# Reordering score reductions, result copies, transposes and the output projection in a fused attention kernel

## The diff under test

Four things change. The causal scores for the maxima with 384 and 512 keys come in a unit's first two steps, the cross ones in the next four, and the causal ones with 256 and 128 keys last. The result copies of both types go from ScalarE to VectorE, ahead of that step's reductions. The result transposes come ahead of the step's value products. The output projection and its residual go from steps 5 and 7 of the batch's first unit to steps 3 and 4 of its second, where the statistics are now made in halves; the rows that follow go to its last two steps, and the router from step 5 to 7 of the third unit. The step that takes the row maxima to rows goes from step 1 to step 0.

```diff
+        A_ORDER = [(0, 2), (0, 3), (1, 0), (1, 1), (1, 2), (1, 3), (0, 1), (0, 0)]
         def a_unit(k):
-            y, r = (1, k) if k < 8 else (0, k - 8)
-            qt, pair = (r // 2 if y else QT - 1 - r // 2), r % 2
-            return y, qt, pair, (SEQ if y else P * (qt + 1))
+            y, qt = A_ORDER[k // 2]
+            return y, qt, k % 2, (SEQ if y else P * (qt + 1))
...
# ScalarE
-                        if v == 1 and g > 0:
-                            exponentials(b, g, v, lambda: copy_o(b, g - 1, 0))
...
-                        elif v == 5:
-                            exponentials(b, g, v, lambda: copy_o(b, g, 1))
-                        else:
-                            exponentials(b, g, v)
-                        if v == 1 and not (last and g == G - 1):
+                        exponentials(b, g, v)
+                        if v == 0 and not (last and g == G - 1):
                             high_rows(b, G * b + g + 1, (g + 1) % 2, "max", g)
...
# VectorE
+            def copy_o(b, g, y):
+                u = G * b + g
+                dve.wait_ge(av_done, AV0 + 8 * u + (4 if y else 8))
...
+                dve.tensor_copy(osb[:, y], ps[:, O_BANK]).then_inc(o_copied, 1)
...
-                        if not (last and g >= 2):
-                            unit_max(G * b + g + 2, g % 2, 2 * v)
-                            unit_max(G * b + g + 2, g % 2, 2 * v + 1)
-                        if v == 1 and not (last and g == G - 1):
-                            middle_rows(G * b + g + 1, (g + 1) % 2)
                         if v == 2 and g > 0:
                             normalize(G * b + g - 1, 0, job(b, "y", g - 1, 0))
                         elif v == 2 and not first:
                             normalize(G * b - 1, 0, job(b, "prev", "y"))
+                        if v == 1 and (g or not first):
+                            copy_o(b if g else b - 1, (g - 1) % G, 0)
+                        if v == 5:
+                            copy_o(b, g, 1)
                         if v == 6:
                             normalize(G * b + g, 1, job(b, "y", g, 1))
-                        if not first and g == 0 and v in (5, 7):
-                            residual(b, (v - 5) // 2)
-                        if not first and (g, v) == (1, 3):
-                            second_stats(b)
-                        if not first and g == 2 and v < 2:
-                            second_rows(b, v)
+                        if not (last and g >= 2):
+                            unit_max(G * b + g + 2, g % 2, 2 * v)
+                            unit_max(G * b + g + 2, g % 2, 2 * v + 1)
+                        if v == 0 and not (last and g == G - 1):
+                            middle_rows(G * b + g + 1, (g + 1) % 2)
+                        if not first and g == 1 and v in (3, 4):
+                            residual(b, v - 3)
+                            second_stats(b, v - 3)
+                        if not first and g == 1 and v >= 6:
+                            second_rows(b, v - 6)
...
# TensorE, in a step: between the scores of heads 1 and 2
+                        if v == 2 and g > 0:
+                            o_to_rows(G * b + g - 1, 0, job(b, "y", g - 1, 0))
+                        elif v == 2 and not first:
+                            o_to_rows(G * b - 1, 0, job(b, "prev", "y"))
+                        if v == 6:
+                            o_to_rows(G * b + g, 1, job(b, "y", g, 1))
                         if v >= 2:
                             times_values(b, g, v - 2)
...
# after the scores of head 3
                         key_scores(b, g, v, 3)
+                        if v == 0 and not (last and g == G - 1):
+                            max_to_rows(G * b + g + 1, (g + 1) % 2, job(b, "max", g))
+                        if not first and g == 0:
+                            if v in (3, 4):
+                                y_to_columns(b, v - 3)
+                        if not first and g == 1 and v in (3, 4):
+                            project_out(b, v - 3)
+                        if not first and g == 2:
+                            if v in (3, 4):
+                                normed_to_columns(b, v - 3)
+                            if v == 7:
+                                router(b)
                         if not (last and g >= 2):
                             score_unit(G * b + g + 2, ahead_b, ahead_g, 2 * v, (1,))
                             score_unit(G * b + g + 2, ahead_b, ahead_g, 2 * v + 1, (0,))
-                        if v == 1 and not (last and g == G - 1):
-                            max_to_rows(G * b + g + 1, (g + 1) % 2, job(b, "max", g))
-                        if v == 2 and g > 0:
-                            o_to_rows(G * b + g - 1, 0, job(b, "y", g - 1, 0))
...
-                        if not first and g == 0:
...
-                            if v in (5, 7):
-                                project_out(b, (v - 5) // 2)
```

More of the change, by code:

```diff
@@ L342, in b_bank @@
             return B_BANK + h % 2, 2
+        A_ORDER = [(0, 2), (0, 3), (1, 0), (1, 1), (1, 2), (1, 3), (0, 1), (0, 0)]
         def a_unit(k):
-            y, r = (1, k) if k < 8 else (0, k - 8)
-            qt, pair = (r // 2 if y else QT - 1 - r // 2), r % 2
-            return y, qt, pair, (SEQ if y else P * (qt + 1))
-        JOBS = [("max", 0), ("prev", "y"), ("prev", "yt0"), ("prev", "yt1"), ("prev", "z0"), ("y", 0, 1), ("prev", "z1"),
-                ("max", 1), ("y", 0, 0), ("y", 1, 1),
-                ("max", 2), ("y", 1, 0), ("prev", "rt0"), ("prev", "rt1"), ("prev", "logits"), ("y", 2, 1),
+            y, qt = A_ORDER[k // 2]
+            return y, qt, k % 2, (SEQ if y else P * (qt + 1))
+        JOBS = [("max", 0), ("prev", "y"), ("prev", "yt0"), ("prev", "yt1"), ("y", 0, 1),
+                ("max", 1), ("y", 0, 0), ("prev", "z0"), ("prev", "z1"), ("y", 1, 1),
+                ("max", 2), ("y", 1, 0), ("prev", "rt0"), ("prev", "rt1"), ("y", 2, 1), ("prev", "logits"),
                 ("max", 3), ("y", 2, 0), ("y", 3, 1)]
@@ L495, in _ @@
             act.dma_start(wg_sb[:], Wg.rearrange("(k p) n -> p k n", p=P)).then_inc(late_in, 16)
-            for s, n in ((exp_done, EXP0), (o_copied, OC0), (xT_ready, XT0), (hT_ready, HT0)):
+            for s, n in ((exp_done, EXP0), (xT_ready, XT0), (hT_ready, HT0)):
                 act.sem_inc(s, n)
@@ L552, in _, with exponentials @@
             act.activation(tanh_g[:], gates_g, ACT.Tanh).then_inc(tanh_ready, 1)
-            def exponentials(b, g, v, before_last=None):
+            def exponentials(b, g, v):
                 y, j, q0 = key_tile(v)
@@ L560, in exponentials @@
                 for h in range(G):
-                    if h == G - 1 and before_last:
-                        before_last()
                     act.wait_ge(b_scores, 4 * step + h + 1)
@@ L565, in exponentials @@
                                    scale=SCALE).then_inc(exp_done, 1)
[L567 to L579, removed]
             def columns_out(b, name):
@@ L599, in attention_batch @@
                     for v in range(8):
-                        if v == 1 and g > 0:
-                            exponentials(b, g, v, lambda: copy_o(b, g - 1, 0))
-                        elif v == 1 and not first:
-                            exponentials(b, g, v, lambda: copy_o(b - 1, G - 1, 0))
-                        elif v == 5:
-                            exponentials(b, g, v, lambda: copy_o(b, g, 1))
-                        else:
-                            exponentials(b, g, v)
-                        if v == 1 and not (last and g == G - 1):
+                        exponentials(b, g, v)
+                        if v == 0 and not (last and g == G - 1):
                             high_rows(b, G * b + g + 1, (g + 1) % 2, "max", g)
@@ L612, in attention_batch @@
                             columns_out(b, ("yt" if g == 0 else "rt") + str(v - 3))
-                        if not first and (g, v) == (2, 5):
+                        if not first and (g, v) == (2, 7):
                             router_exp(b)
@@ L619, in _ @@
             attention_batch(BATCH - 1, False, True)
-            copy_o(BATCH - 1, G - 1, 0)
             def shared_tanh(i):
@@ L687, in _ @@
             dve.memset(minus_half[:], -0.5).then_inc(rstd_const, 1)
-            for s, n in ((a_maxed, AMAX0), (misc_free, MISC0), (hid_ready, HID0), (yout_ready, YO0)):
+            for s, n in ((o_copied, OC0), (a_maxed, AMAX0), (misc_free, MISC0), (hid_ready, HID0), (yout_ready, YO0)):
                 dve.sem_inc(s, n)
@@ L747, in middle_rows @@
                 dve.sem_inc(misc_free, 1)
+            def copy_o(b, g, y):
+                u = G * b + g
+                dve.wait_ge(av_done, AV0 + 8 * u + (4 if y else 8))
+                if isinstance(u, int) and (u, y) == (0, 1):
+                    dve.wait_ge(split_low, NSPLIT * BATCH)
+                    for r in range(SPLIT_RING):
```

(31 more changed lines are left out.)

## The program it belongs to

```python
att  = where(causal, q @ k.T * scale, -inf);  y  = softmax(att)  @ v
attc = qc @ kc.T * scale;                     y += softmax(attc) @ vc
x = x + tanh(g_xattn) * (y @ Wp + bp)
xn = layernorm(x)
out = x + tanh(g_ffn) * (shared(xn) + sum_of_two_experts(xn)) / 3
```

## Where the time went without the edit

| | |
|---|---|
| time, median of 3 (lowest to highest) | 809.92 us (809.11 to 809.94) |
| the profiled execution: its time, its span | 808.95 us, 807.2 us |
| TensorE (PE) busy, share of the span | 765.6 us, 95% |
| VectorE (DVE) busy | 424.9 us, 53% |
| ScalarE (ACT) busy | 393.7 us, 49% |
| GpSimd (POOL) busy | 236.8 us, 29% |
| chain that ended last | PE 79%, DVE 12%, issue 3%, ACT 2% |

### One profiled run, no edit

How to read it: one execution, slowest core, us unless ns; L and a number is a source line. 1 busy time by engine, 2 the same in 40 slices (tenths; PEclk the granted TensorE clock), 3 DMA queues, 4 the chain that set the end, 5 groups by cost and what they waited for, 6 DMA issues and landing times.

```text
span 807.2 us, 12293 instructions
## 1 busy us (share of the span) xinstructions
PE 765.6 (95%) x4012; PEld 394.4 (49%) x4013; DVE 424.9 (53%) x638; ACT 393.7 (49%) x831; POOL 236.8 (29%) x277
## 2 busy tenths in 40 slices
PE   3998989999999999999999999999999999999993
PEld 2554533333433435344343436556565656666662
DVE  1559787777778676877767126633222222222220
ACT  1553467766667775777766951011233333333331
POOL 2684451311122121222113130473123232222222
PEclk9999999999999999999999999999999999999997
DMA  8476663333442234333220035594122323232221
GB/s 231 155 220 197 177 204 93 100 100 100 107 86 69 65 84 106 101 100 73 73 62 3 9 125 189 153 320 166 29 46 44 46 46 46 46 46 46 43 43 19
DMA packets 58560, 80.06 MB, mean 99 GB/s; under 512 B 8721, under 2 KB 45329, under 8 KB 58513
## 3 DMA queue, kind: packets, MB, share of 16 engines
q1 hardware_dynamic: 49408, 68.13, 30.4%
q0 software_dynamic: 7152, 9.34, 7.2%
q10 hardware_dynamic: 1952, 1.98, 1.1%
HBM read 49.86 MB, written 29.56 MB: 98 GB/s over the span
## 4 chain that ended last, share of the span: by engine, by line
PE 79%; DVE 12%; issue 3%; ACT 2%; DMA 2%; POOL 1%; DVEq 0%; ACTq 0%; POOLq 0%
PE ps L1382 17%; PE ps L1243 11%; PE ps L1227 9%; DVE maxes L738 9%; PE ps L1396 8%; PE ps L1208 7%; PE ps L1407 7%; PE ps L1182 4%; PE ps L1416 3%; PE ps L1389 2%; PE ps L1281 2%; PE ps L1257 1%; PE ps L1211 1%; PE ps L1371 1%; ACT arena L564 1%
## 5 line engine op out<-in xcount | busy, mean ns | idle before, releaser
L738 DVE TENSOR_REDUCE maxes<-ps 128x2 f32<-128x1024 f32 (+3 forms) x256 | 252.7, 1022 | 76.6 <-PE ps L1211 40.4
L564 ACT ACTIVATE arena<-ps 128x512 f32<-128x512 f32 (+3 forms) x512 | 239.8, 519 | 94.2 <-PE ps L1227 90.7
L1227 PE MATMUL ps<-arena 98*128 98x512 bf16 (+3 forms) x512 | 168.7, 343 | 4.2 <-ACT arena L564 3.4
L1208 PE MATMUL ps<-arena 96*128 96x512 bf16 (+3 forms) x512 | 156.2, 340 | 7.0 <-DVE maxes L738 6.9
L1382 PE MATMUL ps<-arena 128*128 x312 | 147.2, 595 | 0.0
L1243 PE MATMUL ps<-arena 128*32 128x512 f32 (+3 forms) x1024 | 115.9, 524 | 2.6 <-issue 1.2
L1227 PEld LDWEIGHTS ps<-arena 98*128 98x128 bf16 x512 | 48.5, 97 | 139.7 <-ACT arena L564 122.1
L1116 POOL DMA_INDIRECT out<-arena x39 | 60.6, 1553 | 183.6 <-ACT arena L660 180.7
L901 DVE SCALAR_TENSOR_TENSOR arena<-arena,ps 128x512 f32<-128x512 f32 x39 | 26.8, 688 | 138.7 <-ACT arena L649 138.7
L1062 POOL TENSOR_SCALAR_AFFINE_SELECT arena<-arena 128x512 f32<-128x512 f32 x64 | 40.8, 637 | 134.8 <-ACT arena L564 134.4
L1382 PEld LDWEIGHTS ps<-arena 128*128 128x128 f32 x312 | 55.6, 190 | 41.8 <-issue 40.3
(11 more groups left out here) (144 smaller groups left out, 737.7 us busy)
## 6 DMA issues: line engine op xcount, KB each, us to landing
stacks<-arena SPq DMA_DIRECT2D x32, 384.0 KB, 2.6
arena<-stacks SPq DMA_DIRECT2D x64, 192.0 KB, 3.6
arena<-in_We SPq DMA_DIRECT2D x24, 512.0 KB, 8.1
arena<-stacks SPq DMA_DIRECT2D x64, 128.0 KB, 3.5
arena<-routed_rows SPq DMA_DIRECT2D x39, 129.0 KB, 2.1
arena<-stacks SPq DMA_DIRECT2D x64, 64.0 KB, 3.7
routed_rows<-pad SPq DMA_DIRECT2D x9, 387.0 KB, 4.6
xall<-in_x SPq DMA_DIRECT2D x4, 512.0 KB, 9.3
```

Source lines behind the costliest of these rows:

```text
L564: act.activation(prob[:, v % 4, h, q0:SEQ], ps[:, b_bank(b, g, h)[0], q0:SEQ], ACT.Exp, scale=SCALE).then_inc(exp_done, 1)
L738: dve.tensor_reduce(maxes[:, r, y, 2 * pair:2 * pair + 2, qt], ps[:, slot:slot + 2, 0:keys], AX, ALU.max).then_inc(a_maxed, 1)
L1208: mm = pe.matmul(ps[:, slot + s, 0:keys], stk[0:ROWS, g, 2 * y, h, P * qt:P * qt + P], stk[0:ROWS, g, 2 * y + 1, h, 0:keys], start=True, s ...
L1227: pe.matmul(ps[:, bank, q0:SEQ], stk[0:STACKED, g, 2 * y + 1, h, P * j:P * j + P], stk[0:STACKED, g, 2 * y, h, q0:SEQ], start=True, stop=T ...
```

## Forecast, written ahead of the run

TensorE, 97% busy in attention, was taken as the bound, with its interruptions to be won: 6 us from projection and statistics, 4 from first two steps, 2 from the last two units, 12 in all, giving 799 us (788 to 809).

## Measured

Run time stayed within half a per cent, down by 0.33%.

The changed kernel takes 807.38 us (median of 12, 805.45 to 809.62) beside 809.93 us for the kernel before (12 runs on the same chip): ratio 0.9967, 95% interval 0.9954 to 0.998. It is 0.3% faster, 2.5 us where 11 to 12 were forecast.

The account below looks back on a forecast made before the run.

Parts of the forecast that it names:

- Three microseconds a batch: Second layer norm's projection and statistics, three batches: 1 us from the normalise wait, 2 us from splitting statistics; 6 us net.
- One microsecond lost: Second unit of each of three batches: VectorE's work now as long as TensorE's, costing about 1 us.
- 0.3 us a unit from the first two steps: First two steps of some 13 units: 0.3 us each as the copy leaves ScalarE for VectorE; 4 us.
- Two microseconds in the last two units: Last two units: ScalarE full and VectorE idle, so most of four copies (0.6 us each) is won; 2 us.
- The other side: Sixth step: VectorE's queued copies hold TensorE before transposes, 0.6 us a unit more than saved; 815 us; slower 0.20.
- Moving the projection: Projection, residual and statistics spread over two neighbouring steps: about 1 us from the normalise wait, 2 us from splitting statistics, per batch.

## Looking back

### Why the prediction was right in direction and wrong in size

The prediction said 799 us (788 to 809), 70% for faster. The change made the kernel 0.3% faster, 809.93 to 807.38 us: the direction and the range hold, the sum of 12 us does not. It is 2.5.

**The main cause.** The change takes TensorE's idle time out of nearly every attention unit and puts it back in one unit of a batch, so that a whole later batch falls only from 95.71 to 95.02 us at full clock, 0.69 us. A unit without work of an earlier batch (a plain unit) fell from 22.01 to 21.48 us. In the second unit of each later batch VectorE's queue holds two wide maxima, the residual of the projection and the layer norm's statistics ahead of a result copy that TensorE needs next, and TensorE waits 1.66 us for the copy, and 0.48 us more between the halves of the projection. Its idle time in that unit went from 0.63 to 2.28 us. With the statistics alone moved two or three steps later, the wait fell to 0.42 us, the unit from 27.54 to 26.30, and the kernel took 805.28 us. So by that run the late copy costs about 2 of the 9.5 us that are missing. More of them were never there to be won: the forecast counts on 3.2 us in each later batch (two, and four times 0.3), and TensorE's idle time in such a batch was 2.35 us by the trace before.

The terms of the prediction, one by one:

- *Three microseconds a batch, one from the normalising ahead of the projection and two from splitting the statistics; 6 us in all after one a batch is taken off for VectorE.* This step failed, and it weighs most. The first three units of the second batch took 73.70 us before and 73.54 after (22.31 + 27.54 + 23.69), 0.16 us less. The fault was in reading the chain of waits: it names the release that came last at each step, and VectorE's pieces on it were taken for TensorE standing still. The same trace shows TensorE busy for 1.45 of the 1.50 us ahead of the projection (222.2 to 223.7 us) and for 5.95 of 6.35 us around the statistics (236.7 to 243.05). TensorE's idle time by units was 0.5 to 0.6 us before, about 2.35 us in four units, so by the trace's busy time the 3 us forecast from these two places were more than a whole batch had to give.
- *One microsecond lost because the second unit's VectorE work would be as long as TensorE's.* A cost in the right unit, but for the wrong reason and too small. VectorE is busy 23.09 of 27.54 us there, so it isn't full. The place of the copy in its queue makes the wait. The work of the earlier batch cost 7.7 us over three plain units before (73.70 less three times 22.01) and costs 9.1 after (73.54 less three times 21.48).
- *0.3 us a unit from the first two steps, 4 us.* Right mechanism, too small for a plain unit: 0.53 us there, and 2.35 us over the four units of the first batch (87.59 to 85.24). In the units that carry work of an earlier batch it was lost again. The prediction gave it to the copy and the order; it takes the transposes as well. With the copies back on ScalarE a plain unit took 22.10 us, with the old order 21.90, with the transposes behind the products 21.78. So the 0.53 needs all three, and each one undone made the kernel slower than before the change: 813.47, 812.12 and 818.0 us.
- *Two microseconds in the last two units, where ScalarE was full and VectorE idle.* Mis-sized as well. From the second value products of the last batch's third unit to its last ones the kernel took 28.42 us before and 28.76 after, where the clock fell; two variants that kept full clock there, with only the statistics or the projection placed otherwise, took 27.8, so the change is worth 0.6. ScalarE was not full: before, it was busy for 24.27 of these 28.42 us, TensorE for 26.21. With the copies alone put back on ScalarE the stretch took 29.66 us: their new place is worth 1.9 us, but more than half of it makes good what the rest of the new order costs there.
- *The other side: copies queued among the maxima hold TensorE before each transpose, 815 us.* The mechanism is the one that was found, but in the second unit of a batch only, and there for 1.66 us, not for 0.6 us in each unit. In a plain unit the copy is in time.
- *Moving the projection.* It was counted as a gain of its own. Put back alone, the kernel took 814.48 us: within the new order the old place makes TensorE wait 2.54 us for the residual. Seen from the kernel before it gains nothing, seen from the new order it is needed.

One part of the shortfall was not in the prediction at all. The mean granted clock of TensorE was 0.9938 over 31 runs of the kernel before and 0.9920 over the 12 of the changed one. If all of the span went with the clock, the difference is worth 0.0018 x 807 = 1.4 us, an estimate. Added up from the traces, also an estimate, the change wins at full clock 2.35 us in the first batch, 0.69 in each of the next two, loses 0.27 in the last one's first two units (4.34 less 4.61, as in the second batch) and wins 0.6 in its last two: about 4.1 us. Less 1.4 for the clock that leaves 2.7, beside 2.5 measured. What makes the clock fall was not settled (see the last section).

The change puts the copy on the engine that is slower at it: 0.58 us on ScalarE before, 0.69 on VectorE after. The Trainium skill, page Perfetto Trace Analysis, section Optimizing Scalar/DVE Operations, gives VectorE about 74 ns more overhead than ScalarE per operation on PSUM (125 and 51 ns). The traces agree in sign; the measured difference is 0.11 us, of the whole instruction and not of the overhead alone. At two copies a unit this is small beside where the copy stands in the queue.

### What to carry to other kernels

Before a wait on the chain is counted as a gain, compare it with the idle time of the engine that is nearly full in the same stretch: here four units held 2.35 us by the trace, where 3 us were counted on in three of them. When work moves to an engine with time to spare, look at what stands ahead of it in that engine's queue in every kind of unit, not at the sum of busy times. Parts of a reordering that each hide another's wait must be judged together: here each of four, undone alone, cost 5 to 11 us against the whole.

### What was not expected of the hardware

The changed kernel's trace shows TensorE's granted clock at its lower level, 1.2 GHz, for 3 to 4 us at a time within the attention, three times: from about 365.8, 434 and 457.9 us. In the trace before, it never fell there. The second fall, in the second unit of the last batch, in stretches of 1 us (time, busy time of TensorE, weight loads, VectorE, ScalarE and GpSimd, TensorE's granted clock as a share of full, DMA share, GB/s):

```profile
432.00:433.00 1.00, 0.00 (x0) 0.00 (x0) 0.94 (x5) 0.28 (x2) 0.31 (x1) 1.00 0.00 0
433.00:434.00 1.00, 0.48 (x4) 0.42 (x4) 1.00 (x2) 0.00 (x0) 0.79 (x2) 0.98 0.00 0
434.00:435.00 1.00, 1.00 (x6) 0.20 (x8) 1.00 (x2) 0.00 (x0) 0.44 (x1) 0.50 0.07 16
```

TensorE had stood idle for 1.66 us, waiting for the late copy, and the value products that followed took 1.93 us instead of 1.06. With the projection back in the first unit, the clock fell in the same way behind the wait of 2.54 us at 312 to 314 us. But the same waits passed without a fall in the second batch, and at 365.8 and 457.9 us it fell where TensorE had stood in no such wait, a few matmuls behind the router's 16 of 8 columns (1.90 us each time, from 362.84 and 455.45 us). In the second batch these too passed without a fall, and so they did in every batch of the trace before. So neither the wait nor the router's matmuls are enough to make the clock fall, and neither is needed. The first fall cost a unit about 1.4 us: the third unit of the third batch took 25.09 us, its like in the second batch 23.69. The third cost about 1.0 us: the stretch of the last two units took 28.76 us, and 27.80 in a variant without the fall.
